# First attention of a two-layer decoder: masked fp32r query copies and row-group matmuls in place of bf16 stacks through DRAM

**Trace summary.** The page is one execution under the profiler, slowest core; times in us unless marked ns, Lnnn a source line. Parts: engine busy times, 40 slices in busy tenths (PEclk is TensorE's granted clock), DMA queues, the critical chain, the costliest instruction groups (busy, mean ns, idle before and its releaser), DMA issues. The chain is left out here.

```text
span 1257.2 us, 19737 instructions
## 1 busy us (share of the span) xinstructions
PE 1006.9 (80%) x4878; PEld 695.3 (55%) x4878; DVE 962.1 (77%) x1799; ACT 775.6 (62%) x2017; POOL 315.9 (25%) x480
## 2 busy tenths in 40 slices
PE   4167777576897438888637999999999996699998
PEld 2011111255675325555436888888888885577775
DVE  8379999867787838888885777777777776688886
ACT  3279999644443439999434666666666664444444
POOL 6000000123211510000353343343343333212120
PEclk8655555575998659999858999999999998699999
DMA  2678440000000162230000000000000000000001
GB/s 73 96 107 288 50 42 0 0 1 1 1 0 0 31 107 31 27 31 0 1 1 0 1 1 1 0 0 0 0 0 0 0 1 1 0 1 0 0 0 33
DMA packets 27540, 29.14 MB, mean 23 GB/s; under 512 B 3643, under 2 KB 26735, under 8 KB 27119
## 3 DMA queue, kind: packets, MB, share of 16 engines
q1 hardware_dynamic: 27503, 28.70, 13.0%
HBM read 22.14 MB, written 6.55 MB: 23 GB/s over the span
## 5 line engine op out<-in xcount | busy, mean ns | idle before, releaser
L499 ACT ACTIVATE banks<-banks,ah_minus_max 128x512 f32<-128x512 f32 x256 | 171.2, 1373 | 27.6 <-DVE ah_minus_max L485 27.6
L485 DVE TENSOR_REDUCE ah_minus_max<-banks 128x1024 f32 x128 | 156.0, 1224 | 41.2 <-PE banks L470 30.7
L470 PE MATMUL banks<-a_k_stack,a_q_stack 96*128 x256 | 131.5, 620 | 68.6 <-ACT banks L499 38.1
L1577 POOL TENSOR_SCALAR e_probs<-e_probs,e_inverse 128x589 f32<-128x589 f32 x128 | 97.5, 762 | 227.2 <-DVE e_inverse L1818 227.2
L499 ACT ACTIVATION_READ_ACCUMULATOR banks<-banks,ah_minus_max x256 | 153.8, 920 | 0.0
L1740 ACT ACTIVATE e_probs<-banks,e_minus_max 128x589 f32<-128x589 f32 x128 | 95.8, 749 | 62.6 <-DVE e_minus_max L1822 62.6
L470 PEld LDWEIGHTS banks<-a_k_stack,a_q_stack 96*128 x256 | 26.9, 105 | 173.3 <-issue 170.4
L1321 ACT ACTIVATE dh_probs<-banks,dh_minus_max 128x256 f32<-128x256 f32 x256 | 117.9, 477 | 5.3 <-DVE dh_minus_max L1287 4.5
L1831 DVE TENSOR_TENSOR e_turned_low<-banks,e_turned_high 128x512 fp32r<-128x512 f32 x128 | 88.4, 691 | 32.1 <-ACT e_turned_high L1751 29.5
L1287 DVE TENSOR_REDUCE dh_minus_max<-banks 128x1024 f32 (+1 forms) x64 | 78.2, 1223 | 37.4 <-PE banks L1213 36.1
L1822 DVE TENSOR_REDUCE e_minus_max<-banks 128x1 f32<-128x589 f32 x128 | 97.7, 763 | 4.0 <-PE banks L1612 3.9
(11 more groups left out here) (347 smaller groups left out, 2697.4 us busy)
## 6 DMA issues: line engine op xcount, KB each, us to landing
k_w<-in_w SPq DMA_DIRECT2D x1, 3280.0 KB, 22.9
split_scratch<-a_split_parts SPq DMA_DIRECT2D x8, 384.0 KB, 9.6
a_q_stack<-split_scratch SPq DMA_DIRECT2D x24, 128.0 KB
a_k_stack<-split_scratch SPq DMA_DIRECT2D x24, 128.0 KB
d_q_stack<-split_scratch SPq DMA_DIRECT2D x24, 128.0 KB
k_w<-in_w SPq DMA_DIRECT2D x1, 2048.0 KB, 13.7
k_w<-in_w SPq DMA_DIRECT2D x1, 1992.0 KB, 9.2
split_scratch<-d_split_parts SPq DMA_DIRECT2D x4, 384.0 KB, 5.8
```

What stands on the lines that cost most here:

```text
L470: last = pe.matmul(k.ps[:, 2 * i + j, :], k.q_stack[0:KROWS, b % 2, bass.ds(head, 1), q * P:(q + 1) * P] .rearrange("p a t -> p (a t)"), k ...
L485: dve.tensor_reduce(minus_max[:, bass.ds(pair * 2 + i // 2, 1), 2 * (i % 2):2 * (i % 2) + 2] .rearrange("p a q -> p (a q)"), k.ps[:, 2 * i ...
L499: last = act.activation(k.ps[:, 2 * i + j, :], k.ps[:, 2 * i + j, :], ACT.Exp, bias=minus_max[:, bass.ds(head, 1), q:q + 1] .rearrange("p ...
L1577: pool.tensor_scalar(at, at, inverse[:, q:q + 1], 1.0, ALU.mult, ALU.mult).then_inc(sem["normed"], 1)
```

**Old kernel.**

| what | value |
|---|---|
| time, median of 3 runs | 1250.18 us (1247.21 to 1251.02) |
| profiled execution, its span | 1257.2 us |
| busy in the span: PE, DVE, ACT, POOL | 1006.9, 962.1, 775.6, 315.9 us |
| score matmuls of the first attention (L470), x256 | 131.5 us busy |
| row maxima (L485), x128 | 156.0 us busy, 1224 ns each |
| exponentials (L499), x256 | 171.2 us busy; first start at 70.7 us, last at 240.1 us |
| ScalarE idle before the exponentials | 27.6 us |

**Reference program.**

```python
def _L0_attn_ref(x, w_in, b_in, w_out, b_out):        # x: layernorm of [4, 512, 128]
    scale = 1.0 / math.sqrt(d // h)                   # h = 16, d = 128
    x_proj = (x @ w_in.T + b_in).reshape(b, l, h, -1)
    q, k, v = jnp.split(x_proj, 3, axis=-1)
    att = jnp.einsum('blhd,bmhd->blmh', q, k) * scale
    att = jax.nn.softmax(att, axis=2)
    opt = jnp.einsum('blmh,blhd->blhd', att, v).reshape(b, l, d)
    return opt @ w_out.T + b_out

x = x + _L0_attn_ref(_layernorm(x), ...)
x = x + _L0_xattn_ref(_layernorm(x), ctx_1024, ...)   # then a mixture of experts,
...                                                   # and a second layer of the same three kinds
```

**Modification.** The two stages become one. q and k are no longer split in three bf16 parts and nothing goes through DRAM. ScalarE rounds q and k to fp32r (high) and VectorE forms the remainders (low). The weights and the bias of q are multiplied by the scale in place by GpSimd. The keys stay as they were projected, all 128 channels over the partitions. The queries are copied four times, each copy multiplied by a mask that leaves one of the four heads in every group of 32 rows and zeroes the 24 others; all copies but the two of the first are made by GpSimd. A unit is now two heads of neighbouring groups of 32 rows for one tile of 128 queries: for each head three fp32r matmuls of 32 rows (high x high, high x low, low x high), accumulated in a bank of its own, the two heads alternating. So a unit has six matmuls instead of two. The maxima and exponentials have the sizes of before. The loops of TensorE, VectorE and ScalarE are written out, and the loads of x, constants and weights are reordered. The projection of v comes after the first two units.

```diff
                   ("conv_w", 3), ("conv_b", 1), ("g_lat", 1), ("b_lat", 1), ("g_med", 1), ("b_med", 1),
-                  ("e_bo", 1), ("e_bq", XH), ("e_bk", XH), ("e_bv", XH)]:
+                  ("e_bo", 1), ("e_bq", XH), ("e_bk", XH), ("e_bv", XH), ("head_mask", 4)]:
...
-def attn0_project(nc, k):
+GROUPS, PER_GROUP = 4, 4
+def split_head(eng, k, src, out, b, j):
+    return eng.tensor_scalar(out[:, b, j, :], src[:, b, :].bitcast(F32), col(k, "head_mask", j), 1.0, ALU.mult,
+                             ALU.mult)
+def attn0(nc, k):
     with ExitStack() as ctx:
         m = Stage(nc, ctx, "a_", k)
         n = Norm(m, "norm")
-        s = Split(m)
+        q_high, q_low = m.sb("q_high", [P, B, S], F32R), m.sb("q_low", [P, B, S], F32R)
+        k_high, k_low = m.sb("k_high", [P, B, S], F32R), m.sb("k_low", [P, B, S], F32R)
+        head_high = m.sb("head_high", [P, B, PER_GROUP, S], F32R)
+        head_low = m.sb("head_low", [P, B, PER_GROUP, S], F32R)
...
+        SLOTS, N = 4, B * PER_GROUP * QT * 2
+        minus_max = m.sb("minus_max", [P, N, 2])
...
+        def unit(n):
+            return n // 32, n // 8 % 4, n // 2 % 4, 2 * (n % 2)
...
-            for b in range(B):
+            sp.dma_start(k.x[:, 0:QT, :], x_dram[:, 0:QT, :]).then_inc(k.x_loaded[0], 16)
+            sp.dma_start(k.ident[:, :], k.ident_dram).then_inc(k.small_loaded, 16)
+            sp.dma_start(k.cols[:, :], k.cols_dram).then_inc(k.small_loaded, 16)
+            sp.dma_start(k.x[:, QT:2 * QT, :], x_dram[:, QT:2 * QT, :]).then_inc(k.x_loaded[1], 16)
+            load_weights(sp, k, "ab", 0, COLS["c_gate"][0])
+            for b in range(2, B):
                 sp.dma_start(k.x[:, b * QT:(b + 1) * QT, :], x_dram[:, b * QT:(b + 1) * QT, :]
                              ).then_inc(k.x_loaded[b], 16)
-            sp.dma_start(k.ident[:, :], k.ident_dram).then_inc(k.small_loaded, 16)
-            sp.dma_start(k.cols[:, :], k.cols_dram).then_inc(k.small_loaded, 16)
-            sp.dma_start(k.rows[:, :], k.rows_dram.partition_broadcast(P)).then_inc(k.small_loaded, 16)
-            sp.dma_start(k.ctxT[:, :], k.ctxT_dram).then_inc(k.small_loaded, 16)
-            load_weights(sp, k, "ab", 0, COLS["c_gate"][0])
-            for b in range(B):
-                store_parts(sp, k, s, b, (S, S), k.a_stored)
-                if b == 0:
-                    sp.wait_ge(zeroed, 2)
-                    load_stacks(sp, k, 0, (S, S), k.a_stored, k.a_loaded[0])
...
+        @block.gpsimd
+        def _(pool):
+            m.clear_last(pool)
+            pool.memset(k.minus_half[:, :], -0.5).then_inc(k.constants_set, 1)
+            pool.wait_ge(k.constants_set, 1)
+            norm_rstd(pool, k, n, 0)
+            pool.wait_ge(k.w_loaded["ab"], 16)
+            pool.tensor_scalar(wa[:, 0:D], wa[:, 0:D], scale, 1.0, ALU.mult, ALU.mult).then_inc(sem["scaled"], 1)
+            pool.wait_ge(k.small_loaded, 32)
+            pool.tensor_scalar(col(k, "a_bq"), col(k, "a_bq"), scale, 1.0, ALU.mult,
+                               ALU.mult).then_inc(sem["scaled"], 1)
+            for b in range(1, B):
+                norm_rstd(pool, k, n, b)
+            for b in range(B):
+                pool.wait_ge(sem["q_low"], b + 1)
+                for j in range(0 if b else 1, PER_GROUP):
+                    split_head(pool, k, q_high, head_high, b, j)
+                    split_head(pool, k, q_low, head_low, b, j).then_inc(sem["heads"], 1)
...
+        @block.vector
+        def _(dve):
+            def statistics(b):
+                dve.wait_ge(k.x_loaded[b], 16)
+                norm_statistics(dve, n, k.x, b)
+            def low(b, name, bank, out, high):
+                dve.wait_ge(sem[name + "_high"], b + 1)
+                return dve.scalar_tensor_tensor(out[:, b, :], k.ps[:, bank, :], col(k, "a_b" + name), high[:, b, :],
+                                                ALU.add, ALU.subtract).then_inc(sem[name + "_low"], 1)
+            def low_q(b):
+                low(b, "q", 4 + b, q_low, q_high)
+            def low_k(b):
+                low(b, "k", b, k_low, k_high)
+            statistics(0)
+            norm_apply(dve, n, k.x, 0)
+            statistics(1)
+            norm_apply(dve, n, k.x, 1)
+            statistics(2)
+            low_q(0)
+            dve.wait_ge(sem["q_low"], 1)
+            split_head(dve, k, q_high, head_high, 0, 0)
+            split_head(dve, k, q_low, head_low, 0, 0).then_inc(sem["first_heads"], 1)
+            low_k(0)
+            norm_apply(dve, n, k.x, 2)
+            statistics(3)
+            low_q(1)
+            low_k(1)
+            norm_apply(dve, n, k.x, 3)
+            dve.wait_ge(sem["ctx_done"], 2)
+            dve.wait_ge(k.ctx_loaded, 32)
+            dve.tensor_tensor(k.ctx_v[0:C, :, :], k.ps[0:C, 7, :].rearrange("c (b d) -> c b d", b=B),
+                              row(k, "b_bv", C).unsqueeze(1).broadcast_to([C, B, D]),
+                              ALU.add).then_inc(sem["ctx_copied"], 1)
+            low_q(2)
+            low_k(2)
+            low_q(3)
+            low_k(3)
+            for i in range(N):
+                slot = i % SLOTS
+                dve.wait_ge(sem["scored"], i + 1)
+                dve.tensor_reduce(minus_max[:, i, :], k.ps[:, 2 * slot:2 * slot + 2, :], AX_X, ALU.max,
+                                  negate=True).then_inc(sem["max_ready"], 1)
...
+            def project(b):
+                pe.wait_ge(sem["xT_ready"], b + 1)
+                pe.matmul(k.ps[:, 4 + b, :], wa[:, 0:D], xT[:, b, :], start=True,
+                          stop=True).then_inc(sem["q_done"], 1)
+                pe.matmul(k.ps[:, b, :], wa[:, D:2 * D], xT[:, b, :], start=True,
+                          stop=True).then_inc(sem["k_done"], 1)
+            def scores(i):
+                slot = i % SLOTS
+                b, j, q, g = unit(i)
+                at = slice(q * P, (q + 1) * P)
+                for high, keys, first, last in ((head_high, k_high, True, False), (head_high, k_low, False, False),
+                                                (head_low, k_high, False, True)):
+                    for side in range(2):
+                        rows = slice(32 * (g + side), 32 * (g + side) + 32)
+                        done = pe.matmul(k.ps[:, 2 * slot + side, :], high[rows, b, j, at], keys[rows, b, :],
+                                         start=first, stop=last)
+                done.then_inc(sem["scored"], 1)
+            pe.wait_ge(k.small_loaded, 32)
+            turn(0)
+            pe.wait_ge(sem["scaled"], 2)
+            project(0)
+            turn(1)
+            project(1)
+            pe.wait_ge(k.ctx_loaded, 32)
+            pe.matmul(k.ps[:, 6, 0:B * C], weight(k, "b_k"), k.ctxT[:, :], start=True,
+                      stop=True).then_inc(sem["ctx_done"], 1)
+            for b in range(B):
+                last = pe.matmul(k.ps[0:C, 7, b * D:(b + 1) * D], k.ctxT[:, b * C:(b + 1) * C],
+                                 weight(k, "b_v"), start=True, stop=True)
+            last.then_inc(sem["ctx_done"], 1)
+            turn(2)
+            pe.wait_ge(sem["ctx_copied"], 2)
+            project(2)
+            turn(3)
+            project(3)
+            for i in range(N):
+                b, j, q, g = unit(i)
+                if i == 0:
+                    pe.wait_ge(sem["first_heads"], 1)
+                    pe.wait_ge(sem["k_low"], 2)
+                elif q == 0 and g == 0:
+                    pe.wait_ge(sem["heads"], PER_GROUP * b + j)
+                if i == 1:
+                    pe.wait_ge(sem["k_low"], 4)
+                if i == 2:
+                    pe.wait_ge(sem["q_low"], B)
+                    for c in range(B):
+                        pe.matmul(k.ps[:, 4 + c, :], wa[:, 2 * D:3 * D], xT[:, c, :], start=True,
+                                  stop=True).then_inc(sem["v_done"], 1)
+                    pe.wait_ge(sem["v_taken"], B)
+                if i >= SLOTS:
+                    pe.wait_ge(sem["slot_free"], i - SLOTS + 1)
+                scores(i)
...
+            def high(b):
+                act.wait_ge(sem["q_done"], b + 1)
+                act.activation(q_high[:, b, :], k.ps[:, 4 + b, :], ACT.Identity,
+                               bias=col(k, "a_bq")).then_inc(sem["q_high"], 1)
+                act.wait_ge(sem["k_done"], b + 1)
+                act.activation(k_high[:, b, :], k.ps[:, b, :], ACT.Identity,
+                               bias=col(k, "a_bk")).then_inc(sem["k_high"], 1)
...
+            for i in range(N):
+                slot = i % SLOTS
+                b, j, q, g = unit(i)
+                if i == 2:
+                    for c in range(B):
+                        act.wait_ge(sem["v_done"], c + 1)
+                        act.activation(k.vT[:, c, :], k.ps[:, 4 + c, :], ACT.Identity,
+                                       bias=col(k, "a_bv")).then_inc(sem["v_taken"], 1)
+                act.wait_ge(sem["max_ready"], i + 1)
```

(14 more changed lines are left out.)

**Forecast.** The prediction took ScalarE's exponentials (about 170 us, unchanged) and the wait for the stacks ahead of them as the bounds: 1250 - 35 for the earlier start + 1 for small losses, about 1216 us, range 1200 to 1250.

**After the run.** The edit saved 2.9% of the run time.

The changed kernel takes 1216.97 us, median of four runs (1215.85 to 1219.47), against 1250.6 us (1247.21 to 1260.72). The ratio is 0.9708, 95% interval 0.9673 to 0.9744: 33.6 us less. The profile of the kernel before, with its span of 1257.2 us, can only be of the longest of its four executions, 1260.7 us.

The account below looks back on a forecast made before the run.

Parts of the forecast that it names:

- everything waited for the stacks: Start of the kernel before: first score matmul at 67.98 us, after TensorE waits 30.36 us for the stacks' load.
- two normalizations took 14.19 us beside the clearing: First stage of the kernel before: two normalizations take 14.19 us beside the stacks' clearing, which the change removes.
- the start at 68 us: Kernel before: ScalarE is never idle from 68 us, the point from which the gain at the start was counted.
- the new one at 34 to 40: Changed kernel: steady work begins at 34 to 40 us instead of 68, a gain of about 30 to 35 us.
- its sum subtracted 35: Whole kernel: 1250 - 35 for the earlier start + 1 for small losses, about 1216 us.
- the chain of batches: Start of the changed kernel: four batches remain after weights land at 11.5 us, some 5 us a batch.
- six fp32r matmuls stay inside ScalarE's 1.31 us a unit: TensorE in the attention: with two heads together, a unit takes 3 x 0.40 = 1.2 us at the low clock.
- the strongest way to the other side: Attention: heads in turn, clock at 0.50, 2.4 us a unit, 140 us more, about 1355 us; slower overall had chance 0.18.
- Its other way, in turn at the full clock: Attention: heads in turn at the full clock take 6 x 0.23 = 1.4 us a unit, 10 us lost over 128 units.

**Why the prediction was right, and which of its steps were off.**

**Main cause.** The kernel gains because the run of exponentials begins sooner, not because it runs faster. In usual executions of the kernel before (1248.6 and 1248.9 us) ScalarE's exponentials began at 61.9 and 63.8 us. In the changed kernel they run without a break from 34.70 us, with two of 128 units done at 1.31 us each, which is as good as a beginning at 32.1. That is 29.9 to 31.7 us. The spans of these executions are 31.8 and 31.7 us longer than that of the changed kernel (1246.8 and 1246.7 against 1215.0), so nearly all of it is at the start; the medians differ by 33.6. The exponentials themselves kept 171 us of busy time and 153 records in 50 us.

**The trip through DRAM.** The prediction said that everything waited for the stacks. With the clearing gone and batch 0 no longer waiting for its own parts, the bf16 kernel took 1234.0 us instead of 1251.7 (ratio 0.9856, interval 0.9828 to 0.9884), its exponentials beginning at 45.0 us. So this part of the trip is worth about 18 us, more than half of the gain. It is not only the wait for the stack. In usual executions of the kernel before the sync engine finished issuing the stores of the other batches, queued behind the loads of the stack, 0.8 and 1.1 us before the first scores, and the second stage needs that too; the run took away both. The other 12.9 us at the start are not isolated by a run. The traces show what they may consist of: the first projection of q starts at 9.67 us instead of 15.45 in a usual execution of before, and the changed kernel has no stage boundary and no stores. In the run at 1234.0 us the stores alone kept the sync engine until 40.9 us and held ScalarE for 4.82 us, so a part of the 12.9 us is the trip as well.

**The clearing of the stacks.** The prediction counted as a cost that two normalizations took 14.19 us beside the clearing. In the median this step missed. With the clearing removed, and the matmuls cut from 96 to the 48 rows in use, the ratio was 0.9996 (0.998 to 1.0013), though the normalizations took 0.60 us. The 14.19 us stall belongs to one long execution, 1260.7 us: there TensorE waited 5.97 us for it before it could turn the last batch, at 25.96 us, and the scores came at 67.98 us. In the two usual executions the stall was 7.28 us and ended at 19.2, and TensorE came to the last batch at 19.4 and 19.6, against 20.7 without the clearing: it was hidden behind the batches ahead. The Trainium skill, "SBUF — State Buffer", section "SBUF: two separate sides", calls the port pair of VectorE and GpSimd an exclusive lock, held for a whole instruction, rather than a shared bandwidth. The traces agree that the normalizations got nothing while the clearings ran: the 7.28 us pair ends at 19.2 us, as the second clearing of 3.51 us does. But the wait went on through two instructions there and through four in the long execution, not through one.

**The size of the gain.** Here the forecast was lucky. The prediction took the start at 68 us and the new one at 34 to 40, which is 28 to 34 us, but its sum subtracted 35. The 68 came from the execution of 1260.7 us, ten above the median; usual ones have the first scores at 59.3 and 61.1. Steady work did begin at 34.70 us, inside the forecast, but the first two units had run ahead of the v projection, so it is worth 32.1; and the chain of batches started at 9.67 us and not after 11.5, because the q weights, loaded earlier, were scaled at 6.84. Each of the two starts was put too late, by 2 to 9 us, and the errors cancelled in part. The start was worth 29.9 to 31.7 us, 3 to 5 less than the 35 subtracted. The forecast of 1216 us still met 1217.0, because 2 to 4 us more lie between the medians, which the prediction had no term for.

**TensorE.** The prediction said that six fp32r matmuls stay inside ScalarE's 1.31 us a unit, at the low clock, if the two heads run together. They do: at a granted clock of 0.50 the three pairs of a unit start 0.60, 0.42 and 0.32 us apart, 1.34 in all, and ScalarE is never idle. The margin was smaller than the prediction had it: it put a matmul at 0.40 us at the low clock, but one starts every 0.43 us, so that three slots take 1.28 us and not 1.2. With both heads of a unit in one group of 32 rows, the same matmuls went one by one, every 0.43 us, a unit took 2.16 us, and the kernel took 1325.5 us, 75 us slower than the kernel before. So the gain needs the different row groups. The prediction named as the strongest way to the other side that the heads run in turn at the low clock, with 1355 us. That condition is real: one group of rows brought it about, and the granted clock stayed at 0.50 although TensorE was busy for 50.00 of 50 us. Its other way, in turn at the full clock, did not occur, and its price is 128 x 0.09 = 11.5 us and not 10. The Trainium skill, "TensorEngine Tiling (Array Packing)", section "Key Properties", says that tiles operate independently and can load weights and multiply in parallel; the trace of the changed kernel agrees, with pairs of matmuls of 512 columns that start together, 0.42 us after the pair before them in the middle of a unit.

**The order of the matmuls.** It doesn't matter. With three matmuls of the first head and then three of the second, TensorE still did 224 in 50 us, and the two heads started 0.01 us apart. The Trainium skill, "TensorE: Matmul & The Clock Gate", section "The mechanism", calls matmuls strictly first in, first out in their starts. Here the fourth in the program started beside the first, so the measurement goes the other way and decides.

**What stays open.** How far the gain goes beyond the start. Between the profiled executions 0.1 to 1.9 us remain, in stages whose code is the same; between the medians, 2 to 4. In the stage behind the attention, 32 matmuls took 275 ns at the full clock in the changed kernel and 417 to 421 at the low one in several others, worth 3.1 us. The kernel before had either level in its executions. Whether the changed kernel meets the better one by chance or because of its timing was not tested. The changed kernel with the heads in turn met the low one and took 1221.0 us. It is also open why some executions of the kernel before hold the normalizations twice as long.

**What to carry to other kernels.**

Look for the engine that never rests in the main loop, and ask of a change whether it moves the beginning of that run or its pace; here only the beginning moved, by some 30 us, and about 18 of them went with a wait for data that need not have left SBUF. Heads too small to fill the array can share it, if each unit's matmuls lie in different groups of 32 rows; here three times the matmuls were then free. Take a profile of a usual execution before reading absolute starts from it: this one was ten us above the median, and its 14 us stall was half as long, and hidden, in usual ones.

**What the runs showed of the hardware that was not expected.**

- Two fp32r matmuls of 32 rows by 512 columns in different row groups start 0.003 us apart in the median, and in the middle of a unit such a pair follows the last by 0.42 us at the low clock, 0.23 at the full one; in one row group each matmul takes a slot of 0.43 us alone.
- A row group does not wait for program order: a matmul that stood three places later started 0.01 us after the first.
- TensorE busy for 50.00 of 50 us with matmuls of 32 rows kept the granted clock at 0.50, both with two row groups at work and with one.
- Going on to other row groups saves nothing in the end: the next unit's first pair started 0.32 us after the last pair of the unit ahead of it, but its second pair only 0.60 us later, and the unit took 1.34 us.
- A pair of VectorE normalizations was held for 7.28 us by two GpSimd clearings in two executions and for 14.19 us by four in another, of the same program. Only the longer stall delayed the work behind it.
